# Attentions' preparation: 192 channels contracted as 128 + 64, queries and keys made in blocks of 128

**Profile.** How to read it: one execution, slowest core, us unless ns; L and a number is a source line. 1 busy time by engine, 2 the same in 40 slices (tenths; PEclk the granted TensorE clock), 3 DMA queues, 4 the chain that set the end, 5 groups by cost and what they waited for, 6 DMA issues and landing times. The chain is left out here.

```text
span 1917.5 us, 35003 instructions
## 1 busy us (share of the span) xinstructions
PE 1602.2 (84%) x11224; PEld 1231.6 (64%) x11225; DVE 1080.6 (56%) x3241; ACT 816.2 (43%) x1641; POOL 736.7 (38%) x680
## 2 busy tenths in 40 slices
PE   3889999968999976897988789996499477767997
PEld 2667777747888863775677779995377233347554
DVE  2678888856776633297267523331800599952332
ACT  0457777733555522283145533332355332324221
POOL 2557676721222204252423114442200399930232
PEclk9989999988999977897979669998599799967999
DMA  3243434323334222000000444442500666625321
GB/s 62 45 95 73 83 73 82 75 67 92 105 110 118 68 59 70 1 2 13 1 2 2 131 143 179 167 177 73 129 1 0 178 161 162 156 64 159 101 95 43
DMA packets 219149, 163.90 MB, mean 85 GB/s; under 512 B 115754, under 2 KB 198695, under 8 KB 218525
## 3 DMA queue, kind: packets, MB, share of 16 engines
q1 hardware_dynamic: 206135, 146.94, 28.8%
q0 software_dynamic: 6528, 14.19, 2.6%
q10 hardware_dynamic: 6374, 1.33, 0.4%
HBM read 106.05 MB, written 32.35 MB: 72 GB/s over the span
## 5 line engine op out<-in xcount | busy, mean ns | idle before, releaser
L2156 POOL TENSOR_TENSOR ssm_scan_prod<-ssm_scan_S,ssm_crep 128x1056 f32<-128x1056 f32 x48 | 159.4, 3320 | 146.8 <-DVE ssm_scan_S L2173 146.8
L1279 PE MATMUL a_psum<-a2w_W,a_hT 128*128 128x256 f32 (+1 forms) x640 | 150.9, 383 | 5.4 <-DVE a_z L1071 4.5
L755 PE MATMUL a_psum<-a_W,a_hT 126*128 126x256 f32 x512 | 135.3, 397 | 0.0
L1279 PEld LDWEIGHTS a_psum<-a2w_W,a_hT 128*128 128x128 f32 (+1 forms) x640 | 119.9, 192 | 21.2 <-issue 6.6
L2197 PE MATMUL ssm_scan_psum<-ssm_ST,ssm_EW 112*128 112x512 f32 (+1 forms) x288 | 106.0, 506 | 24.0 <-PEq L1908 20.4
L2173 DVE TENSOR_TENSOR_SCAN ssm_scan_S<-ssm_scan_X,ssm_scan_psum 128x1056 f32<-128x1056 f32 x48 | 113.0, 2354 | 5.5 <-ACT ssm_scan_psum L2185 1.2
L2813 ACT ACTIVATE moe_tiles_GT<-moe_tiles_psum,moe_tiles_mine 128x128 f32<-128x128 f32 x240 | 66.4, 376 | 110.6 <-PE moe_tiles_psum L2764 110.5
L2197 PEld LDWEIGHTS ssm_scan_psum<-ssm_ST,ssm_EW 112*128 112x128 f32 x288 | 52.3, 195 | 92.7 <-issue 69.7
L755 PEld LDWEIGHTS a_psum<-a_W,a_hT 126*128 126x128 f32 x512 | 91.1, 193 | 30.9 <-issue 21.9
L543 POOL TENSOR_TENSOR a_rstd<-a_rstd,a_mhalf 128x8 f32<-128x8 f32 x64 | 105.1, 1642 | 5.0
L2185 ACT ACTIVATE ssm_scan_psum<-ssm_scan_psum 128x1056 f32<-128x1056 f32 x48 | 49.7, 1035 | 121.3 <-PE ssm_scan_psum L2197 121.3
(11 more groups left out here) (654 smaller groups left out, 4059.0 us busy)
## 6 DMA issues: line engine op xcount, KB each, us to landing
ssm_scan_grep<-gains SPq DMA_DIRECT2D x48, 528.0 KB, 4.7
moe_tiles_mine<-moe_W SPq DMA_DIRECT2D x40, 579.0 KB, 3.1
a2w_X<-t SPq DMA_DIRECT2D x192, 96.0 KB
t<-a_O SPq DMA_DIRECT2D x128, 64.0 KB
xrows<-in_x SPq DMA_DIRECT2D x30, 192.0 KB
glu_tiles_mine<-glu_W1r SPq DMA_DIRECT2D x24, 234.5 KB, 3.2
a_X<-xrows SPq DMA_DIRECT2D x60, 91.9 KB, 3.0
a_PX<-t SPq DMA_DIRECT2D x96, 48.0 KB
```

Source lines behind the costliest of these rows:

```text
L755: last = nc.tensor.matmul(KQ[q][:, j, :], hT[0:MAIN, q, PARTS * j:PARTS * j + PARTS], W[0:MAIN, :], start=False, stop=True)
L1279: last = nc.tensor.matmul(KQ[:, j, :], hT[i % 2][0:rows, k, PARTS * j:PARTS * j + PARTS], W[0:rows, k, :], start=(k == 0), stop=(k == 4))
L2156: nc.gpsimd.tensor_tensor(prod[n % 2][:], S[n % 2][:], crep[:, cols], ALU.mult).then_inc(s_prod, 1)
```

**Old kernel.**

| what | value |
|---|---|
| median of 3 runs | 1924.81 us (1924.61 to 1925.4) |
| profiled execution, its own time | 1919.23 us |
| its span, first to last instruction | 1917.5 us |
| PE busy | 1602.2 us (84%) |
| DVE busy | 1080.6 us (56%) |
| ACT busy | 816.2 us (43%) |
| POOL busy | 736.7 us (38%) |
| mean granted clock of TensorE | 0.896 of full speed |
| `at_prep`, from its first DMA issue to the next block's first matmul | 727.24 to 793.05 us |
| `fa_prep`, the same | 887.88 to 962.33 us |

**Task.**

```python
def proj(w, bias):                       # q, k and v, from the normed rows x
    y = jnp.einsum('bsd,ed->bse', x, w) + bias
    return y.reshape(b, s, 12, 16).transpose(0, 2, 1, 3)
scores = jnp.einsum('bhqd,bhkd->bhqk', q, k) / jnp.sqrt(16.0)
out = jnp.einsum('bhqk,bhkd->bhqd', jax.nn.softmax(scores, axis=-1), v)
return jnp.einsum('bsd,ed->bse', out, OW_w) + OW_b
```

**Patch.** The 192 channels are contracted as 128 + 64 in place of 96 + 96 (+ 1 for the bias). `NormedColumns` is used with `halves=False`, so `xT` has the upper 64 channels on partitions 0-63 and again on 64-127. The weights' upper 64 columns are doubled by ACT before they are turned (new lines 1598 and 1599), so the turned weights `W` have them on both halves of the partitions too. A remainder of 64 channels is then a matmul on one half of the array's rows, and the code issues them in pairs, one for each half, with PSUM banks of their own.

Queries and keys together are 384 output channels. They are now three blocks of 128: q low (96) with k channels 96-127, q high (96) with k channels 128-159, k low (96) with k channels 160-191. Block 2 is made as two halves of 208 tokens in two banks, so that its remainders form a pair as well. A chunk has one set of four banks, and the next chunk waits for all evacuations of the chunk before it (`s_e` and `s_f`). DVE evacuates partitions 0-95 of each block (line 1643), ACT partitions 96-127 (line 1621); both add the bias as a per-partition operand. Values come in groups of 8 images, first all 16 remainder instructions, then the 16 main ones; DVE evacuates them and adds `vb`, the bias spread over 65 partitions (line 1648). The row of ones in `xT` goes, the one in `oT` stays. `wait` is the helper that leaves out waits for zero or less.

The core of the diff:

```diff
+                sp.dma_start(raw[0:HALF, 0:2, 0:DIM], dram(*weight("q", 0), [(DIM, HALF), (HALF * DIM, 2), (1, DIM)])).then_inc(s_w, 16)
+                sp.dma_start(raw[HALF:PARTS, 0:3, 0:DIM], dram(*weight("k", HALF), [(DIM, 32), (32 * DIM, 3), (1, DIM)])).then_inc(s_w, 16)
...
+                for b in range(4):
                     for kb in range(2):
...
+                        c = WB * BANK + (2 * b + kb) * PARTS
+                        last = nc.tensor.transpose(ps[:, c:c + PARTS], raw[:, b, PARTS * kb:PARTS * kb + PARTS], ident[:])
+                last.then_inc(s_t, 1)
...
                 def queries_and_keys(chunk):
-                    pe.wait_ge(norm.turned, 2 * (chunk + 1))
-                    for n, (mat, g_, c) in enumerate(jobs):
-                        if c != chunk:
-                            continue
-                        wait(pe, s_e, n - 3)
-                        for kb in range(2):
-                            last = nc.tensor.matmul(ps[0:HALF, (WB + n % 4) * BANK:(WB + n % 4) * BANK + COLS],
...
+                    wait(pe, s_e, 3 * c)
+                    wait(pe, s_f, 3 * c)
+                    for h in range(2):
+                        p0 = EMB * h
+                        nc.tensor.matmul(made(h), W[p0:p0 + EMB, 1, PARTS * h:PARTS * h + PARTS], xT[p0:p0 + EMB, 1, at:at + COLS],
+                                         start=True, stop=False)
+                    for h in range(2):
+                        p0 = EMB * h
+                        nc.tensor.matmul(made(2)[:, h, :], W[p0:p0 + EMB, 1, 2 * PARTS:3 * PARTS], xT[p0:p0 + EMB, 1, at + PART * h:at + PART * h + PART],
+                                         start=True, stop=False)
+                    for b in range(2):
+                        nc.tensor.matmul(made(b), W[:, 0, PARTS * b:PARTS * b + PARTS], xT[:, 0, at:at + COLS], start=False, stop=True).then_inc(s_qk, 1)
...
+                for n in range(IMAGES // GROUP):
+                    if n == 1:
+                        pe.wait_ge(s_e, 3 * NCH)
+                        pe.wait_ge(s_f, 3 * NCH)
+                    wait(pe, s_vs, 4 * (n - 1))
+                    for kb in (1, 0):
+                        for i in range(GROUP):
+                            k, h, x = i // 4, i % 2, (i % 4) // 2
...
+                def last_keys(c):
+                    for b in range(3):
+                        act.wait_ge(s_qk, 3 * c + b + 1)
+                        nc.scalar.activation(kept(kT[32 * b:32 * b + 32, 1, COLS * c:COLS * c + COLS], b), made(b)[HALF:PARTS], ACT.Identity,
+                                             bias=bq[HALF:PARTS, b:b + 1]).then_inc(s_f, 1)
```

More of the change, by code:

```diff
@@ L1468, in _ @@
-                if second:
-                    with nc.allow_non_contiguous_dma(reason="columns of the norm's gain and bias"):
-                        sp.wait_ge(s_c, 1)
-                        for kb in range(2):
-                            sp.dma_start(bpad[:, kb, HALF:], dram(w["lnb"], HALF * kb, [(1, HALF), (1, 1)])).then_inc(s_w, 16)
-                            sp.dma_start(g[:, kb:kb + 1], dram(w["lng"], HALF * kb, [(1, HALF), (1, 1)])).then_inc(s_w, 16)
-                    n += 4
+                sp.dma_start(raw[0:HALF, 0:2, 0:DIM], dram(*weight("q", 0), [(DIM, HALF), (HALF * DIM, 2), (1, DIM)])).then_inc(s_w, 16)
@@ L1531, in _ @@
-                norm.turn(pe, queries_and_keys)
-                for n in range(IMAGES // 2):
-                    wait(pe, s_vs, n - 2)
-                    for i in range(2):
-                        at = SEQ * (2 * n + i)
-                        for kb in range(2):
-                            last = nc.tensor.matmul(ps[0:SEQ, (n % 3) * BANK + DIM * i:(n % 3) * BANK + DIM * i + DIM], xT[0:HALF + kb, kb, at:at + SEQ],
-                                                    WT[0:HALF + kb, kb, 2, :], start=(kb == 0), stop=(kb == 1))
-                    last.then_inc(s_v, 1)
+                    c = chunk
@@ new lines, in queries_and_keys @@
+                    for b in range(2):
+                        nc.tensor.matmul(made(b), W[:, 0, PARTS * b:PARTS * b + PARTS], xT[:, 0, at:at + COLS], start=False, stop=True).then_inc(s_qk, 1)
+                    for h in range(2):
+                        last = nc.tensor.matmul(made(2)[:, h, :], W[:, 0, 2 * PARTS:3 * PARTS], xT[:, 0, at + PART * h:at + PART * h + PART],
+                                                start=False, stop=True)
+                    last.then_inc(s_qk, 1)
+                norm.turn(pe, queries_and_keys)
@@ L1859, in turn, with copy @@
             then(self.COPIES // 2 - 1)
-    def copy(self, act):
+    def copy(self, act, then=None):
         if self.affine:
```

161 lines of the change are left out of this document (110 added, 51 removed).

**After the run.** Run time went down by 1.2%.

The changed kernel takes 1903.03 us (median of 4 runs, 1897.84 to 1907.21), the kernel before 1925.11 beside it on the same chip (4 runs, 1924.61 to 1927.3). The ratio is 0.9879, with a 95% interval of 0.9858 to 0.9899. So it is 22 us faster, and the forecast was 1902.

The account below looks back on a forecast made before the run. TensorE, never idle from first turned tile to the values' end, was taken as the bound. Terms summed to -10.85 us in `at` and -12.05 in `fa`: 1919.23 to 1896.3 profiled, 5.6 more for the median, 1902; 8-in-10 range 1896 to 1912.

Parts of the forecast that it names:

- pair of 416 columns: Queries and keys: two remainder matmuls in opposite halves of the array cost one slot, 0.35 us.
- one change of tiling: TensorE in both preparations: going into pairs and coming out of them costs 0.1 us each.
- hand-over with tiles: Between chunks while TensorE turns the next tiles: waiting for evacuations adds 0.1 us, four times a block.
- hand-over without tiles: Between chunks 3 and 4, with no tiles left to turn: the whole 0.85 us is added.
- first tile of `at`: Start of the `at` preparation: first tile turned 2.2 us later, bounds 0 to +4, with three more loads to issue.
- first tile of `fa`: Start of the `fa` preparation: three more issues and the steps behind them make it 1.4 us later.
- clock, `at`: First chunk of `at`: same loss at 1.2 GHz, plus 0.4 us for starting later, 3.4 either way.
- rival that they pace the chunks (6%): Hand-overs: evacuations set the pace, some 0.9 us in each of ten, giving 1911 us; chance 6%.
- 0.3 that it had named as a sign of being wrong: TensorE idle before line 1562 by over 0.3 us in every chunk, with DVE or ACT as releaser.
- rival of 7 us longer at 1.2 GHz: Clock stays low some 7 us longer in each block, or falls again afterwards: 3.5 us each, 1909; chance 10%.
- Remainders that each wait for their own weights (3%): Both blocks: each remainder's weight load is exposed by 0.28 us, giving 1980 us, by half of that 1952; chance 3%.
- Halves that don't overlap (4%): Both blocks: paired remainders run one after another, -1.8 us in all, giving 1923 us; chance 4%.

Follow-up runs that it names:

- e1: The changed kernel profiled once more with no edit: 1905.93 us, ratio 0.9895.
- e5: The kernel before the change profiled once more with no edit: 1924.78 us in one run.
- e2: Against the changed kernel, all 64-channel remainder matmuls use partitions 0 to 63, so none run in pairs: 1930.14 us, ratio 1.0024.
- e9: Against the changed kernel, each pair of value remainders is followed at once by its two mains, 24 more tiling changes a block: 1914.69 us.
- e6: Against the changed kernel, ACT's three evacuations per chunk are given to DVE: 1924.53 us, ratio 0.999.
- e3: Against the changed kernel, weight loads get their own semaphore and ACT's fill of ones goes to the end of its stream: 1898.42 us, ratio 0.9848.
- after: First profile of the changed kernel; the profiled execution took 1902.59 us.
- e4: Against the changed kernel, 30 transposes of the identity run before TensorE waits for the weights, in both preparations: 1903.0 us, ratio 0.988.

**Why the prediction was right.**

The forecast was -22.9 us in profiled terms. The first pair of profiles gives -16.6, e1 against e5 -13.1, and the medians -22.1. The blocks alone give -19.6 and -21.6. Its mechanism is shown by e2: without pairs the kernel is at 1.0024 of before, though a chunk keeps 1.13 of its 2.15 us, as the forecast had said it would (5.60 to 4.40 without pairs; measured 4.47).

That 1902 was met within 1 us is partly luck. The forecast of the profiled time was 1896.3, and 1902.6 was measured: the blocks gave 3.3 us less than forecast, and everything else took 3.0 more. I then added 5.6 us, by which the first profile of the kernel before lay under its median; in the changed kernel profile and median are 0.4 us apart, so the two errors cancel. e1's median is 1905.9. Term by term, predicted and measured:

| term | predicted | measured | where |
|---|---|---|---|
| pair of 416 columns | one slot, 0.35 | 0.77 for two pairs | 749.89 to 750.66 |
| one change of tiling | 0.1 | 0.147 | e9 |
| chunk at 2.4 GHz | 3.35 | 3.45 | 749.89 to 753.34 |
| hand-over with tiles | +0.1, four times | +0.24 (0.95 against 0.71), three times | 753.34 to 754.29 |
| hand-over without tiles | +0.85 | +0.94 (0.79 shown as idle) | 762.16 to 763.10 |
| values | 16.4 | 16.75 | 766.65 to 783.40 |
| tail | +0.6 | +0.5 | 783.40 to 784.87 |
| first tile of `at` | +2.2 | +2.6 (e1: +2.0) | table |
| first tile of `fa` | +1.4 | +1.5 (e1: +1.5) | table |
| fourth copy to `xT` | +0.45 | +0.65 (`fa`: +0.3) | 739.30 to 742.88 |
| clock, `at` | +0.4 | +1.45 (e1: +0.6) | first chunk |
| clock, `fa` | 0 | -0.8 (e1: -1.1) | first chunk |

With 0.1 us for the change of tiling before the values, the measured terms add up to -7.9 us in `at` and -11.7 in `fa`, the differences of the blocks. Of the 2.95 us that `at` misses the forecast by, the clock is 1.05, the changes of tiling 0.95, the start 0.65 and the hand-overs 0.4; the tail gives 0.1 back.

**The pair.** Reading it off the experts' stage was right: a slot for two, for 128 columns and for 416. The change of tiling was read as 0.1 and is 0.147 (e9). The values have 8 changes, and 8 x 0.047 = 0.38 us is what they are over (0.35). The chunk is the same: 3.15 us of slots and two changes at 0.147 make 3.44, measured 3.45.

**The hand-over.** The mechanism is the forecast's: TensorE turns the next tiles for 0.7 us while the last evacuation runs, and waits for the rest. The rest was set too low: the buffers are free 0.95 us behind the chunk's last slot, within the forecast's 0.85 to 1.0, so 0.24 us remain and not 0.1. e2 has the same 0.94 without pairs, so the pairs are not the cause. The count was off too. Five chunks have four hand-overs, three with tiles and one without, not four and one.

**Evacuations.** The rival that they pace the chunks (6%), with 0.9 us in each of ten, did not come at that price, since ACT and DVE share them. But they do end every hand-over, so the forecast's "by my rows it doesn't" is wrong by 0.24 us a chunk, just under the 0.3 that it had named as a sign of being wrong. e6 shows that with one engine the gain is lost. The statement that GpSimd's `kown` stays hidden held: it waits 17.5 us for keys and TensorE never for it.

**The starts.** `fa` came out as computed, although the releaser is another one. In `at` the +2.2 rested on a release that comes 1.7 us later with three loads more to issue. The weights are turned 3.0 us later than before (735.59 against 732.61), and e3, which doesn't wait for the issues behind the weights, is back at 9.3 us. So the cause is that wait, and it is issuing, not landing. SP's last issue ends 5.2 us after the start of the block in before, 7.2 in e1 and 7.8 in after, and the release follows within 0.2. So the three more and partly longer loads cost 2.0, and after has 0.6 more by one expert load that took 1.16 us to issue.

**The clock.** Its term was one value with 3.4 us either way, and measured it is +1.45 and +0.6 in `at`, -0.8 in `fa`. e4 shows what it costs: in `at`, with a busy TensorE ahead, the first chunk is 2.6 us shorter than in after and the turning of the tiles 1.0, in a block that is 5.2 us shorter. The rival of 7 us longer at 1.2 GHz did not come.

**The remaining rivals.** Remainders that each wait for their own weights (3%): no, the four remainder instructions start within 0.77 us. Halves that don't overlap (4%): e2 is that case made, at 1930 us. I had given 1923; most of the difference is the first chunk, which loses 4.3 us in either block (8.78 less 4.47), where the kernel before loses 1.2 and 2.5.

What stays open is the variation of everything else, 1777 to 1791 us. A wait for DMA and the granted clock of one stage are named in it; why the transfers arrive earlier and the clock rises sooner in one execution than in the next, no run here tells.

**What to carry to other kernels.**

A contraction of 192 is best made as 128 + 64 only if the 64-row remainders can be paired in opposite halves of the array, for unpaired it was 0.2% slower than 96 + 96, and if they are grouped, for each change of tiling cost 0.15 us. Before such a change compare the evacuation of a whole chunk on each engine, from the first block that is ready, with TensorE's new period: with DVE alone it took 4.1 us and undid everything. With a single set of buffers compare also the distances of chunks with and without other work between them. Where they are equal (4.40 us here), the evacuation sets the pace, even if the profile shows no wait. Then look at what stands before the first matmul: a semaphore that is only raised behind loads which nobody needs yet cost 2.4 to 3 us of a block here, and a first chunk at 1.2 GHz up to 2.6.

**What the runs showed of the hardware.**

- Two instructions on 64 rows each, in opposite halves, take one slot of 416 columns (0.77 us for four, 1.48 when both use the same half), with new weights for each.
- A change between full rows and 64-row halves costs 0.147 us (e9, 24 changes).
- In e4 the granted clock fell from 1.00 in a pause of 0.97 us, which followed 1.79 us of work and a pause of 2.67; in e6 the chunk behind a pause of 2.85 us ran at a granted 0.51. Twelve one-column matmuls take 2.72 us at a granted 0.50, 0.23 each, though TensorE shows busy all through.
- In the same kernel the first chunk took 6.06 us in one execution and 5.18 in another, with starts 0.5 us apart (742.88 and 743.36). Differences under 1.5 us in a block that starts at 1.2 GHz can't be read from one profile.
